# Attention stage of a fused layer on Trainium2: two heads taken in turn, with a score buffer, an output bank and a row-sum bank for each

## The chip, the cores and the metric

The kernel runs on the 8 cores of one Trainium2 chip. Each core works on its own sequence of the batch with the same program; nothing is exchanged between cores. The metric is the time of the slowest core in microseconds (us) on the device. An engine is named as in the profile: PE (TensorE, matmuls), PEld (its weight loads), DVE (VectorE), ACT (ScalarE), POOL (GpSimd) and SP (SyncE, which only issues DMAs here).

## The reference, cut to what matters

One layer: layer norm, causal attention with rotary embedding and grouped heads (32 query heads, 8 key/value heads, head size 128), multiplied by the SiLU of a small mixture of four low-rank experts, and added to the input.

```python
x = L0_attn_hidden_states            # (8, 2048, 4096), one batch entry per core
xn = _layernorm(x, axis=-1)
s = _L0_attn_ref(xn, Wq, Wk, Wv, Wo) # causal attention, 32 heads, 8 kv heads, D = 128
g = _silu(_L0_ffn_ref(xn, A, B, Wr)) # 4 experts of rank 16, top 2
x = x + s * g
# inside the attention, per head:
scores = jnp.einsum('bhqd,bhkd->bhqk', q, k) / math.sqrt(D)
scores = jnp.where(causal, scores, -1e9)
attn = jax.nn.softmax(scores, axis=-1)
out = jnp.einsum('bhqk,bhkd->bqhd', attn, v)
```

## The kernel before, in words

The program has three stages. Stage 1 (lines 232 to 579) normalizes the input and projects it to Q, K and V, which go to DRAM (`QTs`, `KTs`, `Vs`). Stage 2 (lines 597 to 759) is the attention, one head after another, into the SBUF tensor `OTr`. Stage 3 (lines 763 to 821) is the output projection with the gate and the residual. The change touches stage 2 only.

Instructions are recorded by hand in program order with `sch.op(engine, ..., reads, writes)`. Every engine runs its own list in the order in which it was recorded. Where an operation reads or writes a buffer, `_Sched._record` (line 58) adds the waits: on the last writer, and for a write on the last reader of every engine. Only PE skips waits on itself; ACT and DVE wait for their own earlier instruction where two touch the same buffer.

In stage 2 all tensors stand transposed: keys or head size on the 128 partitions, queries in the free dimension. The loops run over 8 groups `g` (one key/value head each), 4 heads `hl` of a group, and 4 query tiles of 512 (`TT`). One pass through the innermost loop is called an iteration here. Query tile `tile` looks at `nsb` = 4 tile + 4 blocks of 128 keys, taken two at a time: `npair` = 2, 4, 6 or 8 pairs. The last two pairs lie on the diagonal, where block columns ahead of `vis` are left out (512, 384, 256 and 128 columns remain) and a 128x128 mask is multiplied in.

For a pair `j` there are four recorded pieces:

- `rec_scores(j)`: two matmuls (L667) into `pt_ps[j % 3]`, a PSUM buffer of two banks. There are three of them.
- `rec_exp(j)`: one exponential over 1024 columns (L683), or two shorter ones on the diagonal (L690) with a mask multiply each on DVE (L698), into `pt_sb[j % 4]`.
- `rec_pv(j)`: two matmuls with V (L713) that accumulate into `ot_ps`, and two with a column of ones (L722) that accumulate the row sums into `denrb_ps`. There is one bank of each.
- `rec_tail`, once per iteration: Ln (L737) and Exp (L739) of the row sums on ACT, which make their reciprocal in `recb`; a matmul (L742) that broadcasts it to 128 partitions, into the row sums' own bank; a copy to `rb_sb` (L744) and the multiply into `OTr` (L748) on DVE.

The order of an iteration: scores 0 and 1; then the tail of the iteration before (it waits in `pending_tail`); then for each `j` the exponential `j`, PV of `j - 3` (`LAG`), scores of `j + 2`; then the PVs that are left. At a group's start SP issues the loads of the next group's K and V (`rec_kv_dma`, lines 622 and 625), then the first two `qt` tiles (`rec_qt`, line 640); each iteration issues the `qt` load of the one after next.

PSUM has 8 banks per core, and stage 2 takes all: 3 x 2 for `pt_ps`, one for `ot_ps`, one for `denrb_ps`.

Of the kernel before, what the change touches and what calls it, by code (L numbers as in the profile page):

```python
# [170 lines left out]
def build_nc(debug=False):  # L171
# [409 lines left out]
    with ExitStack() as p23:  # L581
# [15 lines left out]
        with ExitStack() as p2:  # L597
# [5 lines left out]
            recb = p2.enter_context(nc.sbuf_tensor("recb", [1, TT], BF16))  # L603
            rb_sb = p2.enter_context(nc.sbuf_tensor("rb_sb", [128, TT], F32))

            pt_ps = [p2.enter_context(nc.psum_tensor(f"ptp{i}", [128, 2 * TT], F32)) for i in range(3)]
            ot_ps = p2.enter_context(nc.psum_tensor("otp", [128, TT], F32))
            denrb_ps = p2.enter_context(nc.psum_tensor("denrb", [128, TT], F32))
# [5 lines left out]
            b_recf = _Buf("recf"); b_recb = _Buf("recb"); b_rbsb = _Buf("rb_sb")  # L614
            b_ptps = [sch.new_psum_buf(f"ptp{i}") for i in range(3)]
            b_otps = sch.new_psum_buf("otp")
            b_denrb = sch.new_psum_buf("denrb")
# [12 lines left out]
            for g in range(NKV):  # L630
# [3 lines left out]
                iters = [(g * 4 + hl, tile) for hl in range(4) for tile in range(NTILE)]  # L634
# [10 lines left out]
                for hl in range(4):  # L645
                    h = g * 4 + hl
                    for tile in range(NTILE):
                        qsl = it % 4
                        t0 = tile * TT
                        if it + 2 < len(iters):  # L650
                            rec_qt(it + 2)
                        osl = it % 2
                        nsb = t0 // 128 + 4
                        npair = nsb // 2
                        nblk = nsb

                        def rec_scores(j):
                            par = j % 3
                            for half in range(2):
                                sb = 2 * j + half  # L660
                                S0 = sb * 128
                                vis0 = max(0, S0 - t0)
# [3 lines left out]
                                       r=qt[qsl][:, vis0:TT]:  # L666
                                       t.matmul(o, l, r, start=True, stop=True),  # L667
                                       reads=[b_ktg[gsl], b_qt[qsl]], writes=[b_ptps[par]])

                        rec_scores(0)  # L670
                        if npair > 1:
                            rec_scores(1)
                        while pending_tail:
                            pending_tail.pop(0)()

                        def rec_exp(j):
                            par = j % 3
                            psb = j % 4
                            vis = [max(0, (2 * j + half) * 128 - t0) for half in range(2)]
                            if vis[0] == 0 and vis[1] == 0:  # L680
                                sch.op("sc", lambda s, o=pt_sb[psb][:, 0:2 * TT],
                                       i=pt_ps[par][:, 0:2 * TT]:
                                       s.activation(o, i, AF.Exp, bias=SHIFT_c, scale=ISD_c),  # L683
                                       reads=[b_ptps[par], b_cf], writes=[b_ptsb[psb]])
                            else:
                                for half in range(2):
                                    v0 = half * TT + vis[half]
                                    sch.op("sc", lambda s, o=pt_sb[psb][:, v0:(half + 1) * TT],
                                           i=pt_ps[par][:, v0:(half + 1) * TT]:
                                           s.activation(o, i, AF.Exp, bias=SHIFT_c, scale=ISD_c),  # L690
                                           reads=[b_ptps[par], b_cf], writes=[b_ptsb[psb]])
                            for half in range(2):
                                sb = 2 * j + half
                                if sb * 128 >= t0:
                                    v0 = half * TT + vis[half]
                                    sch.op("ve", lambda v, o=pt_sb[psb][:, v0:v0 + 128],
                                           a=pt_sb[psb][:, v0:v0 + 128], bb=mask01:
                                           v.tensor_tensor(o, a, bb, ALU.mult),  # L698
                                           reads=[b_ptsb[psb], b_const], writes=[b_ptsb[psb]])

                        def rec_pv(j):
                            psb = j % 4
# [3 lines left out]
                            for half in range(2):  # L706
                                sb = 2 * j + half
                                v0 = vis[half]
                                sch.op("pe", lambda t, o=ot_ps[:, v0:TT],
                                       l=vg[gsl][:, sb * 128:(sb + 1) * 128],  # L710
                                       r=pt_sb[psb][:, half * TT + v0:(half + 1) * TT],
                                       st=(first and half == 0), sp=(last and half == 1):
                                       t.matmul(o, l, r, start=st, stop=sp),  # L713
                                       reads=[b_vg[gsl], b_ptsb[psb]], writes=[b_otps])
# [11 lines left out]
                        for j in range(npair):  # L726
                            rec_exp(j)
                            if j >= LAG:
                                rec_pv(j - LAG)
# [174 lines left out]
```

## Time and profile before

| | us |
|---|---|
| Median of the 2 runs shown | 4388.77 (4305.41 and 4472.12) |
| Profiled execution, on the device | 4070.88 |
| Its span, slowest core | 4069.4 (the eight cores: 4040.9 to 4069.4) |
| PE busy in the span | 3478.3 (85%) |
| ACT busy | 1198.5 (29%) |
| DVE busy | 746.1 (18%) |
| The 1024-column exponentials, L683 | 430.7 in 384 instructions |
| The diagonal exponentials, L690 | 301.2 in 512 |
| Ln of the row sums, L737 | 75.0 in 128 |
| Scores, PV and row sums, L667, L713, L722 | 350.3, 360.7 and 359.8 |

The profile is of one execution, and its times are those of the slowest core. Matmuls are pipelined: the duration of one is its latency, and what it costs in a row of others is the distance between their starts. Share of busy time is an average over stages with different limits; the attention stage lies between 1869 and 3127 us of the span. The granted clock of TensorE is given as a share of full speed: 1.00 is 2.4 GHz, 0.50 is 1.2 GHz, and a value between is a mean over a stretch with both.

### The profile page before, as it was taken

Reading aid. Unit: us, or ns where it says so; the run is one execution under the profiler, and the core shown is the slowest. Engines: PE = TensorE matmul, PEld = TensorE weight load, DVE = VectorE, ACT = ScalarE, POOL = GpSimd, SP = SyncE. Lnnn points to the kernel's source line nnn. Section 1 sums busy time; section 2 is a strip of 40 time slices with the busy share of each in tenths; the row PEclk is TensorE's granted clock in tenths of the full one; section 3 lists DMA queues with packets and bytes.
Section 4 is the critical chain, followed back from the end, with each engine's and each line's share of the span. In section 5 each row is a group of like instructions: output and inputs, shape, how many; then the busy total and the mean of one; then the engine's idle time right before and its main releaser. Section 6 shows DMA issues by size and latency. Waiting matters only on the chain.

```text
span 4069.4 us, 39968 instructions; the slowest of 8 cores (4040.9 to 4069.4 us)
## 1 busy us (share of the span) xinstructions
PE 3478.3 (85%) x14886; PEld 1339.7 (33%) x15180; DVE 746.1 (18%) x1462; ACT 1198.5 (29%) x1448; POOL 84.3 (2%) x145
## 2 busy tenths in 40 slices
PE   2588999993689999995787877877888999999998
PEld 0233444441234444441121121211222444444443
DVE  2201111113210111111222222222221111111111
ACT  2100111121101111114676676766775000000000
POOL 1000000000000000000000000000000000000000
PEclk8789999996899999997898898888898999999999
DMA  7432555754342454432000000010000444444442
GB/s 83 74 65 42 93 96 91 114 96 55 54 73 43 94 94 96 92 70 66 24 15 24 23 15 24 10 29 22 15 15 30 103 114 109 109 112 106 117 101 78
DMA packets 130397, 273.32 MB, mean 67 GB/s; under 512 B 40672, under 2 KB 89952, under 8 KB 109536
## 3 DMA queue, kind: packets, MB, share of 16 engines
q0 software_dynamic: 51984, 153.28, 25.2%
q1 hardware_dynamic: 78224, 117.47, 8.0%
q8 instruction: 125, 2.05, 0.2%
q14 instruction: 64, 0.52, 0.1%
HBM read 365.27 MB, written 58.72 MB: 104 GB/s over the span
## 4 chain that ended last, share of the span: by engine, by line
PE 81%; ACT 7%; DVE 4%; issue 4%; DMA 3%; SPq 0%; DVEq 0%; ACTq 0%; POOL 0%; POOLq 0%
PE sqp L523 27%; PE stp L796 22%; PE denrb L722 8%; PE otp L713 8%; PE svp L381 6%; PE ptp L667 5%; ACT pt L683 4%; DMA xsq<-xT 2%; DVE rb_sb L744 1%; DMA qt<-QTs 1%; PE prp L286 1%; ACT xsq L277 1%; PE dlp L803 1%; PE rotp L533 1%; PE midp L496 1%
## 5 line engine op out<-in xcount | busy, mean ns | idle before, releaser
L523 PE MATMUL sqp<-xnT,wg 128*128 128x512 bf16 x5014 | 1114.5, 380 | 9.2 <-DVE mid_sb L500 3.7
L796 PE MATMUL stp<-OTr,wo 128*128 128x512 bf16 x4011 | 892.9, 380 | 6.9 <-DVE OTr L748 2.1
L523 PEld LDWEIGHTS sqp<-xnT,wg 128*128 128x128 bf16 x5120 | 501.1, 98 | 610.9 <-issue 9.8
L796 PEld LDWEIGHTS stp<-OTr,wo 128*128 128x128 bf16 x4096 | 396.1, 98 | 499.5 <-issue 32.9
L667 PE MATMUL ptp<-qt,ktg 128*128 128x512 bf16 (+3 forms) x1241 | 350.3, 386 | 115.0 <-DMA qt<-QTs 65.3
L713 PE MATMUL otp<-pt,vg 128*128 128x512 bf16 (+3 forms) x1242 | 360.7, 372 | 98.2 <-DVE pt L698 71.2
L683 ACT ACTIVATE pt<-ptp,cf_sb 128x1024 bf16<-128x1024 f32 x384 | 430.7, 1183 | 3.7 <-PE denrb L722 1.5
L526 ACT CAST qraw<-sqp 128x1024 bf16<-128x1024 f32 x80 | 81.0, 1012 | 1027.9 <-PE sqp L523 1002.7
L722 PE MATMUL denrb<-pt,const_sb 128*1 128x512 bf16 (+3 forms) x1280 | 359.8, 365 | 1.9
L690 ACT ACTIVATE pt<-ptp,cf_sb 128x512 bf16<-128x512 f32 (+3 forms) x512 | 301.2, 612 | 100.4 <-PE ptp L667 61.8
L807 ACT ACTIVATE gt<-dlp 128x1024 bf16<-128x1024 f32 x64 | 65.5, 1023 | 845.0 <-PE dlp L803 844.9
L381 PE MATMUL svp<-xnT,wg 128*128 128x512 bf16 x1000 | 246.3, 408 | 30.0 <-DVE xnT L344 28.2
L539 DVE TENSOR_TENSOR rotb<-rotb,trig_sb 128x1024 bf16<-128x1024 bf16 x80 | 55.4, 692 | 1010.9 <-ACT rotb L536 1010.9
L810 DVE TENSOR_TENSOR outst<-stp,gt 128x1024 f32<-128x1024 f32 x64 | 78.4, 1225 | 766.0 <-ACT gt L807 766.0
L667 PEld LDWEIGHTS ptp<-qt,ktg 128*128 128x128 bf16 x1280 | 93.9, 102 | 337.2 <-issue 316.9
L698 DVE TENSOR_TENSOR pt<-pt,const_sb 128x128 bf16<-128x128 bf16 x512 | 113.8, 225 | 484.2 <-ACT pt L690 457.5
L713 PEld LDWEIGHTS otp<-pt,vg 128*128 128x128 bf16 x1280 | 88.5, 99 | 316.3 <-issue 288.5
L744 DVE COPY rb_sb<-denrb 128x512 f32<-128x512 f32 x128 | 88.5, 692 | 502.5 <-PE denrb L742 502.5
L286 PE MATMUL prp<-xsq,const_sb 128*1 128x512 bf16 x192 | 54.1, 451 | 142.4 <-ACT xsq L277 142.4
L737 ACT ACTIVATE recf<-denrb 1x512 f32<-1x512 f32 x128 | 75.0, 586 | 289.6 <-PE denrb L722 287.5
L381 PEld LDWEIGHTS svp<-xnT,wg 128*128 128x128 bf16 x1024 | 105.4, 104 | 164.7 <-issue 62.0
L722 PEld LDWEIGHTS denrb<-pt,const_sb 128*1 128x1 bf16 x1280 | 54.6, 81 | 254.6 <-issue 254.6
(75 smaller groups left out, 1131.1 us busy)
## 6 DMA issues: line engine op xcount, KB each, us to landing
wg<-Wblk POOLq DMA_DIRECT2D x96, 1024.0 KB, 10.0
wo<-Wo_blk POOLq DMA_DIRECT2D x32, 1024.0 KB, 11.9
xt<-xT SPq DMA_DIRECT2D x32, 1024.0 KB, 10.7
outT<-outst SPq DMA_DIRECT2D x64, 512.0 KB, 3.8
xsq<-xT POOLq DMA_DIRECT2D x8, 2048.0 KB, 29.7
QTs<-qsp SPq DMA_DIRECT2D x64, 256.0 KB, 6.3
qt<-QTs SPq DMA_DIRECT2D x128, 128.0 KB, 2.3
Vs<-vstag SPq DMA_DIRECT2D x16, 256.0 KB, 6.3
```

What stands on the lines that cost most here:

```text
L286: t.matmul(o, l, r, start=st, stop=sp),
L381: t.matmul(o, l, r, start=st, stop=sp),
L523: t.matmul(o, l, r, start=st, stop=sp),
L526: sch.op("sc", lambda s, o=qraw[ps][:], i=sqp[ps][:]: s.copy(o, i), reads=[b_sqp[ps]], writes=[b_qraw[ps]])
L667: t.matmul(o, l, r, start=True, stop=True),
L683: s.activation(o, i, AF.Exp, bias=SHIFT_c, scale=ISD_c),
L690: s.activation(o, i, AF.Exp, bias=SHIFT_c, scale=ISD_c),
L698: v.tensor_tensor(o, a, bb, ALU.mult),
L713: t.matmul(o, l, r, start=st, stop=sp),
L722: t.matmul(o, l, r, start=st, stop=sp),
L744: sch.op("ve", lambda v, o=rb_sb[:], i=denrb_ps[:]: v.tensor_copy(o, i), reads=[b_denrb], writes=[b_rbsb])
L796: t.matmul(o, l, r, start=st, stop=sp),
```

## The change

Two heads of a group are now taken together (`hp` counts the two pairs of heads, `st_` the head within the pair), and for each query tile the work of both is recorded in turn. One pass through the new inner loop covers one query tile of two heads.

- PSUM: `pt_ps` has two buffers, one per head, in place of three that rotate; `ot_ps` and `denrb_ps` have two banks each, one per head. The total stays 8 banks.
- Order: for each `j` the scores of head 0 and of head 1; at `j` = 0 the two tails of the pass before; the exponentials of both; then PV of `j - 1` for both. PV of the last pair closes the pass. `LAG` is gone.
- `pt_sb`: still four buffers; the slot is (2 j + head) % 4.
- Tail: the same five instructions for head 0 and then for head 1. `recb` is doubled; `recf` and `rb_sb` stay single.
- `qt`: the list of tiles is in the new order, and each pass issues the two loads for the next one. K and V loads are as they were.

The number of matmuls, exponentials, masks, tails and bytes is the same.

```diff
-            recb = p2.enter_context(nc.sbuf_tensor("recb", [1, TT], BF16))
+            recb = [p2.enter_context(nc.sbuf_tensor(f"recb{i}", [1, TT], BF16)) for i in range(2)]
             rb_sb = p2.enter_context(nc.sbuf_tensor("rb_sb", [128, TT], F32))
 
-            pt_ps = [p2.enter_context(nc.psum_tensor(f"ptp{i}", [128, 2 * TT], F32)) for i in range(3)]
-            ot_ps = p2.enter_context(nc.psum_tensor("otp", [128, TT], F32))
-            denrb_ps = p2.enter_context(nc.psum_tensor("denrb", [128, TT], F32))
+            pt_ps = [p2.enter_context(nc.psum_tensor(f"ptp{i}", [128, 2 * TT], F32)) for i in range(2)]
+            ot_ps = [p2.enter_context(nc.psum_tensor(f"otp{i}", [128, TT], F32)) for i in range(2)]
+            denrb_ps = [p2.enter_context(nc.psum_tensor(f"denrb{i}", [128, TT], F32)) for i in range(2)]
...
-                iters = [(g * 4 + hl, tile) for hl in range(4) for tile in range(NTILE)]
+                iters = [(g * 4 + 2 * hp + st_, tile)
+                         for hp in range(2) for tile in range(NTILE) for st_ in range(2)]
...
-                for hl in range(4):
-                    h = g * 4 + hl
+                for hp in range(2):
                     for tile in range(NTILE):
-                        qsl = it % 4
-                        t0 = tile * TT
+                        heads = (g * 4 + 2 * hp, g * 4 + 2 * hp + 1)
+                        qsl2 = (it % 4, (it + 1) % 4)
                         if it + 2 < len(iters):
                             rec_qt(it + 2)
-                        osl = it % 2
+                        if it + 3 < len(iters):
+                            rec_qt(it + 3)
+                        t0 = tile * TT
                         nsb = t0 // 128 + 4
                         npair = nsb // 2
-                        nblk = nsb
...
+                        def rec_scores(j, st_):
+                            par = st_
...
-                        rec_scores(0)
-                        if npair > 1:
-                            rec_scores(1)
-                        while pending_tail:
-                            pending_tail.pop(0)()
...
-                        LAG = 3
+                        def slot_of(j, st_):
+                            return (2 * j + st_) % 4
...
                         for j in range(npair):
-                            rec_exp(j)
-                            if j >= LAG:
-                                rec_pv(j - LAG)
-                            if j + 2 < npair:
-                                rec_scores(j + 2)
-                        for j in range(max(npair - LAG, 0), npair):
-                            rec_pv(j)
-                        def rec_tail(h=h, t0=t0):
-                            rf = recf[0:1, 0:TT]
-                            sch.op("sc", lambda s, o=rf, i=denrb_ps[0:1, :]:
-                                   s.activation(o, i, AF.Ln), reads=[b_denrb], writes=[b_recf])
-                            sch.op("sc", lambda s, o=recb[0:1, :], i=rf:
-                                   s.activation(o, i, AF.Exp, scale=NEG1_c),
-                                   reads=[b_recf, b_cf], writes=[b_recb])
-                            sch.op("pe", lambda t, o=denrb_ps[:], l=ones_row, r=recb[0:1, :]:
-                                   t.matmul(o, l, r, start=True, stop=True),
-                                   reads=[b_const, b_recb], writes=[b_denrb])
-                            sch.op("ve", lambda v, o=rb_sb[:], i=denrb_ps[:]: v.tensor_copy(o, i),
-                                   reads=[b_denrb], writes=[b_rbsb])
-                            sch.op("ve", lambda v, o=OTr[:, h * S + t0: h * S + t0 + TT],
-                                   a=ot_ps[:], bb=rb_sb[:]:
-                                   v.tensor_tensor(o, a, bb, ALU.mult),
-                                   reads=[b_otps, b_rbsb], writes=[b_OTr])
+                            rec_scores(j, 0)
+                            rec_scores(j, 1)
+                            while pending_tail:
+                                pending_tail.pop(0)()
+                            rec_exp(j, 0, slot_of(j, 0))
+                            rec_exp(j, 1, slot_of(j, 1))
+                            if j >= 1:
+                                rec_pv(j - 1, 0, slot_of(j - 1, 0))
+                                rec_pv(j - 1, 1, slot_of(j - 1, 1))
+                        rec_pv(npair - 1, 0, slot_of(npair - 1, 0))
+                        rec_pv(npair - 1, 1, slot_of(npair - 1, 1))
...
+                        def rec_tail(h_=heads, t0=t0):
+                            for st_ in range(2):
+                                rf = recf[0:1, 0:TT]
+                                sch.op("sc", lambda s, o=rf, i=denrb_ps[st_][0:1, :], st_=st_:
+                                       s.activation(o, i, AF.Ln), reads=[b_denrb[st_]], writes=[b_recf])
+                                sch.op("sc", lambda s, o=recb[st_][0:1, :], i=rf, st_=st_:
+                                       s.activation(o, i, AF.Exp, scale=NEG1_c),
+                                       reads=[b_recf, b_cf], writes=[b_recb[st_]])
+                                sch.op("pe", lambda t, o=denrb_ps[st_][:], l=ones_row,
+                                       r=recb[st_][0:1, :], st_=st_:
+                                       t.matmul(o, l, r, start=True, stop=True),
+                                       reads=[b_const, b_recb[st_]], writes=[b_denrb[st_]])
+                                sch.op("ve", lambda v, o=rb_sb[:], i=denrb_ps[st_][:], st_=st_:
+                                       v.tensor_copy(o, i),
+                                       reads=[b_denrb[st_]], writes=[b_rbsb])
+                                sch.op("ve", lambda v, o=OTr[:, h_[st_] * S + t0: h_[st_] * S + t0 + TT],
+                                       a=ot_ps[st_][:], bb=rb_sb[:], st_=st_:
+                                       v.tensor_tensor(o, a, bb, ALU.mult),
+                                       reads=[b_otps[st_], b_rbsb], writes=[b_OTr])
                         pending_tail.append(rec_tail)
-                        it += 1
+                        it += 2
```

## Rows read from the trace of the kernel before

**Rows 1.** The page: its first line.

```profile
span 4069.4 us, 39968 instructions; the slowest of 8 cores (4040.9 to 4069.4 us)
```

**Rows 2.** Stretch table: length, busy time per engine (instructions), granted clock, DMA.

```profile
1869.28:3126.95 1257.67, 1002.78 (x3891) 248.98 (x3968) 288.29 (x768) 882.75 (x1152) 0.00 (x0) 0.89 0.06 19
```

**Rows 3.** Waits in the attention stage: total us, times, longest.

```profile
PE ptp L667 <- DMA qt<-QTs: 65.3, 7, 34.2
```

**Rows 4.** Stretch table: iterations for tiles 2, 3, 0 and 1.

```profile
2039.95:2050.09 10.14, 8.79 (x39) 2.20 (x38) 2.29 (x6) 7.91 (x10) 0.00 (x0) 1.00 0.05 15
2050.09:2063.21 13.12, 11.61 (x50) 2.98 (x49) 2.29 (x6) 10.32 (x12) 0.00 (x0) 1.00 0.04 11
2063.21:2069.42 6.21, 3.02 (x15) 0.83 (x14) 2.16 (x6) 3.55 (x6) 0.00 (x0) 0.90 0.07 21
2069.42:2077.13 7.71, 6.40 (x25) 1.58 (x26) 2.28 (x6) 5.76 (x8) 0.00 (x0) 0.86 0.05 18
```

**Rows 5.** Order of time, tile 2: start, us, engine, line, operation, count, idle.

```profile
2039.95 1.04 PE L667 MATMUL ptp<-qt,ktg 128*128 128x512 bf16 x4
2040.12 0.59 ACT L737 ACTIVATE recf<-denrb 1x512 f32<-1x512 f32 x1 [1.48 <-PE denrb L722]
2040.80 0.72 ACT L739 ACTIVATE recb<-recf,cf_sb 1x512 bf16<-1x512 f32 x1
2041.42 4.45 ACT L683 ACTIVATE pt<-ptp,cf_sb 128x1024 bf16<-128x1024 f32 x4
2041.66 0.37 PE L742 MATMUL denrb<-recb,const_sb 1*128 1x512 bf16 x1 [0.67 <-ACT recb L739]
2042.14 0.69 DVE L744 COPY rb_sb<-denrb 128x512 f32<-128x512 f32 x1 [2.85 <-PE denrb L742]
2042.75 0.59 PE L667 MATMUL ptp<-qt,ktg 128*128 128x512 bf16 x2 [0.18 <-ACT pt L683]
2042.93 0.69 DVE L748 TENSOR_TENSOR OTr<-otp,rb_sb 128x512 bf16<-128x512 f32 x1
...
2044.22 0.59 PE L713 MATMUL otp<-pt,vg 128*128 128x512 bf16 x2
2044.74 0.59 PE L722 MATMUL denrb<-pt,const_sb 128*1 128x512 bf16 x2
...
2048.61 0.55 PE L713 MATMUL otp<-pt,vg 128*128 128x512 bf16 x2
...
2049.57 0.34 PE L713 MATMUL otp<-pt,vg 128*128 128x256 bf16 x2
```

**Rows 6.** Order of time, tile 0.

```profile
2064.68 2.52 ACT L690 ACTIVATE pt<-ptp,cf_sb 128x512 bf16<-128x512 f32 x4
...
2066.80 1.06 DVE L698 TENSOR_TENSOR pt<-pt,const_sb 128x128 bf16<-128x128 bf16 x4
...
2067.49 0.54 PE L713 MATMUL otp<-pt,vg 128*128 128x512 bf16 x2 [2.20 <-DVE pt L698]
```

**Rows 7.** Groups by shape: count, busy us, mean ns; idle before, releasers.

```profile
L690 ACT ACTIVATE pt<-ptp,cf_sb 128x512 bf16<-128x512 f32 x128 | 97.7, 763 | 73.8 <-PE ptp L667 61.8 <-PE denrb L722 11.9
...
L690 ACT ACTIVATE pt<-ptp,cf_sb 128x384 bf16<-128x384 f32 x128 | 85.8, 670 | 12.5 <-ACT pt L690 0.7
```

**Rows 8.** Stretch table: seams, the stretch behind one, tile-2 iterations of 11.68 us.

```profile
2040.99:2044.22 3.23, 1.88 (x9) 0.56 (x9) 1.38 (x2) 3.23 (x4) 0.00 (x0) 1.00 0.00 0
2063.94:2067.49 3.55, 0.37 (x1) 0.12 (x2) 1.88 (x5) 2.99 (x6) 0.00 (x0) 1.00 0.13 37
1920.68:1932.36 11.68, 10.28 (x38) 2.37 (x37) 2.28 (x6) 8.13 (x10) 0.00 (x0) 0.85 0.04 13
1921.72:1924.95 3.23, 1.88 (x8) 0.56 (x8) 1.38 (x2) 3.23 (x4) 0.00 (x0) 0.99 0.00 0
1924.95:1928.35 3.40, 3.40 (x10) 0.71 (x9) 0.00 (x0) 2.73 (x4) 0.00 (x0) 0.51 0.00 0
3060.68:3072.36 11.68, 10.18 (x39) 2.37 (x38) 2.29 (x6) 8.13 (x10) 0.00 (x0) 0.85 0.03 11
```

## What the change is predicted to do

> **What bounds the kernel now.** I read the page's first line for the size, the stretch table (busy time and granted clock per stretch) for the attention stage, the waits inside that stage, the stretch table again for single iterations, the instructions in order of time around the seams between iterations, and last the stretch table for what the clock does behind the seams. The reader is to see that only the attention stage is touched, that no engine in it is full, which seams leave TensorE idle, and when the clock falls.
>
> The profiled execution spans 4069.4 us [rows 1]. The attention stage, from the first score matmul to the last OTr multiply, is 1257.67 us of it, with ScalarE busy 882.75 us (70%) and a mean granted clock of 0.89 [rows 2]. The stage is 32 heads of four iterations, one per query tile. At seven group starts TensorE waited for `qt`, 65.3 us in all, the longest 34.2 us [rows 3], which lies before the first score; so 31.1 us are inside the stage and the heads take (1257.67 - 31.1) / 32 = 38.3 us each, 76.7 us per two heads.
>
> A tile-2 iteration takes 10.14 us and a tile-3 iteration 13.12 us, at a granted clock of 1.00 (2.4 GHz); tiles 0 and 1 take 6.21 and 7.71 us at 0.90 and 0.86 [rows 4]. In the middle of a tile TensorE has no stall: PV at 2044.22, row sums at 2044.74, so 0.52 us per pair of 512-column matmuls. At a seam the tail (Ln, Exp, broadcast) stands between: the broadcast stands idle 0.67 us for `recb`, and the next scores 0.18 us for a freed `ptp` [rows 5]. Tile 0 is nearly all latency: its first PV waited 2.20 us for masks [rows 6].
>
> **The change, part by part.** Same matmuls, exponentials, tails and DMAs (two `qt` loads per unit where one went per iteration; on SP's queue they stand at a group start behind the same two K/V loads as before, so I leave those 31 us as they are). Only order and buffers change: two heads run in turn, each with one `ptp` in place of three shared ones, and PV follows one step behind in place of three. I call one tile of two heads a unit and work it out in us from its first score matmul.
>
> *Inside a tile.* Four 512-column scores take 1.04 us to the end of the last, some 0.22 apart; a pair takes 0.52, so a change of kind costs about 0.1 [rows 5]. A step of both heads is 0.98 (scores) + 4 x 0.525 = 3.08 us, against 2 x 3 x 0.525 = 3.15. Score j+1 of the first head needs its own exponential j: 0.1 + 1.18 + 0.15 (the first of the four that start at 2041.42 ends 2042.60; scores follow at 2042.75) = 1.43 us, while TensorE has 0.44 + 0.1 + 2.1 = 2.64 us of other work. The lost third `ptp` costs nothing here: ScalarE needs 2 x 1.09 (four in 4.45 us [rows 5]) in 3.08.
>
> *The seam.* Here the new order is dearer: both tails stand on ScalarE ahead of the new unit's exponentials. Ln to Exp is 0.68 us [rows 5] and Exp takes 0.72; the second Ln overwrites the one `recf`, so it starts when the first Exp has ended, 1.49 after the first Ln; the second Exp runs 2.17 to 2.89, and the first new exponential starts at 2.79 (0.62 after an Exp's start, as 2040.80 to 2041.42). The first head's last row sums are issued 0.53 before the unit ends, so the first Ln starts at -0.36. TensorE: scores 0 to 0.98; first broadcast 1.18; second 2.67; first exponential 2.43 to 3.61, so the next scores of head one at 3.76; second exponential ends at 4.70, so those of head two at 4.85; first PV 5.3. VectorE (copy 0.69, multiply 0.79 after it [rows 5], twice) has freed both `otp` by then. Of these 5.3 us TensorE works 2.4.
>
> *The end of a unit.* First diagonal pair: scores 0.85, PV and sums 0.96 a head (2048.61 to 2049.57); second pair 0.53 a head [rows 5]. The exponentials of the first pair are 0.763 + 0.670 [rows 7], 1.47 with gaps; four take 2.52 [rows 6], so the second pair 1.05. The second pair's scores of head two wait 0.35 us for head two's first exponentials. From there to the end: 0.17 + 0.35 + 0.27 + 1.91 + 1.06 = 3.76.
>
> *The units at full clock.* Tile 2: 5.3 + 2.1 + 2 x 3.08 + 2.95 + 3.76 = 20.3 (two iterations before: 20.28). Tile 3, two steps more: 26.4 (26.24). Tile 1, two steps less: 14.1 (15.4). Tile 0: first exponentials end at 3.9 and 5.3, second scores at 4.05 and 5.45, PV 5.65 to 7.55, last exponential 7.35, its masks 0.55 and two hand-overs later 8.2, end 8.7 (12.4). Sum 69.5 per two heads. The overlap pays in tiles 0 and 1 alone; in tiles 2 and 3 what it hides at the unit's end goes back at the seam.
>
> *The clock.* In tile 0 TensorE is busy 0.37 of 3.55 us [rows 8], and behind it the clock falls (the 0.90 and 0.86 of rows 4). At the tile-2 seam it is busy 1.88 of 3.23 us and the clock holds in the one head; in another, with the same 1.88, it then stands at 0.51 (nearly all at 1.2 GHz) for 3.40 us and the iteration takes 11.68, so 1.54 us for one fall. Eight of 32 tile-2 iterations are like that, the first from 1920.68, the last from 3060.68 [rows 8]. Counted in the same way the new seam is busy 0.37 + 0.37 + 0.6 + 0.6 = 1.9 in the 4.3 us from 0.98 to 5.3, emptier than the one that fell in one head of four, fuller than tile 0. I take three falls in four, at 2.0 us each (a short fall 1.54; tile 1's 0.86 means 2.2 us at half speed; one twice as long as the short one costs 3): 3 x 0.75 x 2.0 = 4.5 per two heads. Tile 0's PV, 2.96 us, costs at most 2.9 more at half speed; I take 2.0. Together 69.5 + 6.5 = 76.0 against 76.7: -0.7 x 16 = -11 us. At seven group starts the tails run while `qt` is waited for; there the first exponential waits for its scores alone, 1.9 us sooner than above and 1.0 sooner in the old order: -0.9 x 7 = -6. The last tail of all is one longer: +1.5. **Sum: -16 us**, 4070.88 to about 4055.
>
> *The bounds.* Falls in tile 0 alone, 71.5: -83 - 6 = -89 us. No fall at all, 69.5: -121. Three sure falls at 3 us and 2.9 in tile 0, 81.4: +75 - 6 = +69.
>
> The Trainium skill, "TensorE: Matmul & The Clock Gate", section "A second HAM failure mode: psum-queue depth-cycling", tells of a kernel in which short idles between groups of matmuls, the matmuls themselves at full speed, were enough to make the clock swing between its levels. Taken as it stands every seam falls, and the sum would be the upper bound. The 11.68 us iteration agrees; the 10.14 us one, with the same idles, does not.
>
> **The rivals.** (a) *The clock holds at the seams*: -89 us, 2.0 to 2.2% faster. For it: the tile-2 seam held in 24 of 32 heads. Against: the new one is emptier. (b) *The clock falls at every seam and stays down.* It decides the other way (+81 us, 2%) from where two heads take 82.1 us, 6.1 more than forecast; a step of both heads takes some 2.6 us more at half speed, so that is two or three steps more at 1.2 GHz. For it: the low clock behind tile 0 reaches through tile 1 (0.86). Stays three times the short one give 3 x 4.6 + 2.9 = 16.7 over the 69.5, +152 - 6 = +146 us. Against: in the 11.68 us iteration the clock was back as soon as TensorE had run full steps, and the units of tiles 2 and 3 consist of these. [...] (c) *The seam is less serial than I have it*, 0.1 to 0.7 us in each of 64: 6 to 45 us less, still no change.
>
> **How the numbers follow.** About 2% is what a measurement of this kernel can tell from no change. Forecast and (c): 0.70; (a): 0.20; (b): 0.10. So faster 0.20, same 0.70, slower 0.10. The profiled execution (4070.88) stands 7.2% below the median of the two runs shown, 4388.77, which lie at 4305 and 4472: executions differ by more than this change does. I put the difference on the median: 4388.77 - 16 = 4373. The range has to hold both levels: from 4070.88 - 89, about 3980 (the clock holds, at the profiled level), to 4388.77 + 69, about 4458; what lies outside is (b), and (a) without any fall.
>
> **What would show it.** Right: tile-2 units of 20 to 23 us and tile-0 units of 9 to 11; the second broadcast some 1.5 us behind the first; more stretches at 0.50 behind the seams of tiles 1 to 3; less wait of PV for masks; ScalarE busy as before, near 883 us. Wrong: units of tiles 2 and 3 clearly under 20 and 26 us (the seam overlaps), a stage clock above 0.93 (rival a) or below 0.80 (rival b).

## The result

| | before | after |
|---|---|---|
| Median of all runs, us | 4167.33 (10 runs, 4067.4 to 4472.12) | 4049.89 (11 runs, 4041.75 to 4561.03) |
| Ratio of the two kernels, 95% interval | 1 | 0.9943 (0.993 to 0.9956) |
| Profiled execution, us | 4070.88 | 4049.89 |
| Attention stage of its slowest core, us | 1257.67 [rows 2] | 1242.56 |
| Granted clock in that stage | 0.89 [rows 2] | 0.87 |

The changed kernel is 0.57% faster: real, but within the 2% that was called no change. Executions of either kernel come in a fast group, which alone the ratio compares, and a slower one, in which the four cores of a die show a lower granted clock (in the slowest of the changed kernel four cores at 0.81 to 0.82, the other four at 0.93); of the ten of the kernel before five lie between 4067 and 4073 us, and the two shown before the prediction, 4305 and 4472, are not among them.

The span of the profiled executions fell by 4069.4 - 4048.4 = 21.0 us. The stage holds 15.1 of them; 5.8 lie ahead of it, in work that was not changed (another core is the slowest, core 2 in place of core 0). The page of the changed kernel, its first line and the line of busy PE:

```profile
span 4048.4 us, 40626 instructions; the slowest of 8 cores (4024.6 to 4048.4 us)
PE 3515.9 (87%) x15180; PEld 1347.0 (33%) x15180; DVE 747.4 (18%) x1462; ACT 1212.2 (30%) x1448; POOL 84.6 (2%) x145
```

The stretch table of the changed kernel (length, busy time of PE, PEld, DVE, ACT and POOL with instructions, granted clock, DMA share, GB/s): the stage; a unit (one query tile of two heads) for tile 2 at full clock, one for tile 2 with a fall, one each for tiles 3, 0 and 1; the one unit of tile 1 and the one of tile 3 that ran at full clock; the seam of the first two units, from the last of the first four scores to the first PV; and the stretch behind the seam of the second.

```profile
1863.52:3106.08 1242.56, 1027.70 (x3968) 256.67 (x3968) 289.64 (x768) 896.32 (x1152) 0.00 (x0) 0.87 0.07 19
2826.08:2846.38 20.30, 17.27 (x76) 4.68 (x75) 4.58 (x12) 16.19 (x21) 0.00 (x0) 1.00 0.04 14
2976.92:2998.76 21.84, 18.80 (x76) 4.69 (x74) 4.57 (x12) 16.19 (x21) 0.00 (x0) 0.92 0.04 13
2998.76:3026.25 27.49, 24.62 (x100) 6.36 (x98) 4.57 (x12) 20.98 (x25) 0.00 (x0) 0.94 0.03 10
3026.25:3037.01 10.76, 7.45 (x28) 1.75 (x26) 4.47 (x12) 7.27 (x13) 0.00 (x0) 0.68 0.08 26
2961.74:2976.92 15.18, 12.75 (x51) 3.23 (x51) 4.58 (x12) 11.56 (x16) 0.00 (x0) 0.89 0.07 19
...
2187.95:2202.35 14.40, 11.29 (x52) 3.10 (x51) 4.57 (x12) 11.66 (x17) 0.00 (x0) 1.00 0.06 19
2379.00:2405.14 26.14, 23.18 (x100) 6.24 (x99) 4.57 (x12) 20.67 (x25) 0.00 (x0) 1.00 0.03 11
...
2827.06:2831.36 4.30, 1.89 (x8) 0.60 (x8) 2.77 (x4) 4.13 (x5) 0.00 (x0) 1.00 0.01 2
2977.90:2982.20 4.30, 1.89 (x8) 0.60 (x8) 2.77 (x4) 4.13 (x5) 0.00 (x0) 1.00 0.00 0
2982.20:2985.60 3.40, 3.40 (x9) 0.33 (x7) 0.00 (x0) 1.54 (x2) 0.00 (x0) 0.51 0.00 0
```

Set beside the iterations of [rows 4]: two for tile 2 were 20.28 us, and the unit takes 20.30 where the clock holds. Two for tile 0 were 12.4 us, the unit takes 10.76, though its clock is 0.68. The seams of the two tile-2 units are alike to the hundredth (1.89 us busy of 4.30), and behind one of them the clock falls. The fall is the rule: on this core, of the 48 units of tiles 1 to 3, the three shown at 1.00 (14.40, 20.30 and 26.14 us) are all that ran at full clock, and in the other 45 the clock goes to 0.50 within the first 6 us. Over all eight cores it does so in 321 of 384 such units. The stage of the slowest core has 62 such stretches where the kernel before has 42.

The same seam in order of time (start, us, engine, line, operation, count, idle before): 

```profile
2825.65 0.59 ACT L737 ACTIVATE recf<-denrb 1x512 f32<-1x512 f32 x1 [0.88 <-PE denrb L714]
...
2826.08 1.04 PE L667 MATMUL ptp<-qt,ktg 128*128 128x512 bf16 x4
...
2827.14 0.59 ACT L737 ACTIVATE recf<-denrb 1x512 f32<-1x512 f32 x1
2827.19 0.37 PE L743 MATMUL denrb<-recb,const_sb 1*128 1x512 bf16 x1
...
2828.44 4.45 ACT L676 ACTIVATE pt<-ptp,cf_sb 128x1024 bf16<-128x1024 f32 x4
...
2828.68 0.37 PE L743 MATMUL denrb<-recb,const_sb 1*128 1x512 bf16 x1 [1.12 <-ACT recb L739]
...
2829.77 0.59 PE L667 MATMUL ptp<-qt,ktg 128*128 128x512 bf16 x2 [0.72 <-ACT pt L676]
...
2830.86 0.59 PE L667 MATMUL ptp<-qt,ktg 128*128 128x512 bf16 x2 [0.50 <-ACT pt L676]
2831.29 0.59 PE L705 MATMUL otp<-pt,vg 128*128 128x512 bf16 x2
```

The second Ln starts 1.49 us after the first, the first of the new unit's exponentials 2.79 us after the first Ln, the first PV 5.21 us after the first score. And the waits in the stage (total us, times, longest), the first line of the kernel before, the others of the changed one:

```profile
PE otp L713 <- DVE pt L698: 71.2, 32, 2.3
```

```profile
PE denrb L743 <- ACT recb L739: 66.7, 68, 1.1
PE ptp L667 <- DMA qt<-QTs: 61.2, 7, 32.6
...
PE otp L705 <- DVE pt L691: 9.1, 6, 1.8
```

The wait of PV for masks, 2.20 us in the one tile-0 iteration of [rows 6], is nearly gone: 9.1 us over the whole stage in place of 71.2. The group starts are as in [rows 3]: 28.6 of the 61.2 us lie inside the stage.

### The profile page after: what moved, and what is told of

Same layout as the page of the kernel before. It is cut to its first block, busy times and chain, and to the rows that moved or that the text cites. A ratio compares the mean times of both kernels' runs of the same rounds, so it can differ in the third digit from the quotient of the medians.

```text
span 4048.4 us, 40626 instructions; the slowest of 8 cores (4024.6 to 4048.4 us)
## 1 busy us (share of the span) xinstructions
PE 3515.9 (87%) x15180; PEld 1347.0 (33%) x15180; DVE 747.4 (18%) x1462; ACT 1212.2 (30%) x1448; POOL 84.6 (2%) x145
## 4 chain that ended last, share of the span: by engine, by line
PE 81%; ACT 9%; issue 4%; DMA 3%; DVE 3%; SPq 0%; ACTq 0%; DVEq 0%; POOL 0%; POOLq 0%
PE sqp L523 27%; PE stp L798 22%; PE denrb L714 7%; PE otp L705 7%; PE ptp L667 6%; PE svp L381 6%; ACT pt L683 3%; ACT pt L676 2%; DMA xsq<-xT 2%; PE prp L286 1%; ACT recf L737 1%; DMA qt<-QTs 1%; ACT xsq L277 1%; PE dlp L805 1%; PE rotp L533 1%
## 5 line engine op out<-in xcount | busy, mean ns | idle before, releaser
L667 PE MATMUL ptp<-qt,ktg 128*128 128x512 bf16 (+3 forms) x1280 | 344.5, 381 | 165.9 <-DMA qt<-QTs 61.2
L676 ACT ACTIVATE pt<-ptp,cf_sb 128x1024 bf16<-128x1024 f32 x384 | 439.1, 1194 | 128.2 <-PE ptp L667 126.2
L705 PE MATMUL otp<-pt,vg 128*128 128x512 bf16 (+3 forms) x1280 | 387.7, 388 | 10.1 <-DVE pt L691 9.1
L714 PE MATMUL denrb<-pt,const_sb 128*1 128x512 bf16 (+3 forms) x1280 | 373.6, 376 | 0.0
L705 PEld LDWEIGHTS otp<-pt,vg 128*128 128x128 bf16 x1280 | 96.8, 102 | 240.4 <-issue 204.3
L384 ACT CAST qraw<-svp 128x1024 bf16<-128x1024 f32 x16 | 16.2, 1012 | 318.8 <-PE svp L381 318.8
```

## The experiments

The theory: the overlap pays in tiles 0 and 1; at each seam two tails in a row on ScalarE hold back the first exponential, TensorE stands, and the clock falls behind it. The rivals: the lost third score buffer, or PV one step behind, sets the seam; the clock is a bystander. The runs of e1 to e3 shared one chip and their runs of the kernel before, so did e4 to e7, and e8 and e9. Ratios are to the kernel before. A repeat below means that score matmuls whose result already stands in its buffer are done again.

**e1: keep TensorE busy at the seam.** The function that repeats the second head's first scores is handed to the tail:

```diff
+                            if tile == 0 and j == 1:
+                                for _ in range(5):
+                                    rec_scores(j, 0)
                             rec_scores(j, 1)
                             while pending_tail:
-                                pending_tail.pop(0)()
+                                pending_tail.pop(0)(lambda: rec_scores(0, 1))
...
                                        reads=[b_const, b_recb[st_]], writes=[b_denrb[st_]])
+                                if again is not None:
+                                    for _ in range((3, 1)[st_]):
+                                        again()
```

> Edit: the changed kernel, with score matmuls of the second head repeated (same result into the same buffer) in the idle time of the seam, three pairs behind the first broadcast and one behind the second, and in tile 0 five repeats of the first head's second pair. Nothing is left out; 8 to 16 matmuls more per unit. Theory (idle TensorE at the seam lets the clock fall, and the fall is what costs): the stretches at 0.50 in the attention stage go from some 57 to 15 or fewer, units of tiles 2 and 3 come near 20.3 and 26.4 us, and the kernel gets faster though it does more: 3950 to 3985 us, ratio to before 0.97 to 0.98. Rival 1 (the seam costs only its serial chain, the clock is a bystander): units stay at 21.8 and 27.6, 4040 to 4060 us, ratio 0.993 to 0.999. Rival 2 (the repeats get in the way of the chain): slower than the changed kernel, ratio above 0.997.

Measured: ratio 0.9818 (0.9796 to 0.984). Against 0.9943 that is 1.25%, some 51 us, gained by matmuls whose results nobody needs. The stretch table: the stage, a tile-2 unit and its seam.

```profile
1862.36:3055.75 1193.39, 1053.08 (x4632) 304.98 (x4632) 291.07 (x768) 899.05 (x1152) 0.00 (x0) 0.98 0.07 20
1957.68:1978.43 20.75, 19.10 (x84) 5.31 (x82) 4.57 (x12) 16.30 (x21) 0.00 (x0) 1.00 0.00 1
1958.65:1963.20 4.55, 3.52 (x15) 1.12 (x15) 2.77 (x4) 4.02 (x5) 0.00 (x0) 1.00 0.00 0
```

The clock of the stage is 0.98; what is left of the falls lies at the stage's start and behind the seven group starts. The unit is 0.45 us longer than 20.30, the repeats' own price: head two's first exponential waits 0.35 us for them. The clock is no bystander. The ratio just missed the expected 0.97 to 0.98. What went back: some 20 us for the repeats' price in tiles 1 to 3, and 10.8 us at the group starts, where the waits for `qt` inside the stage were 39.4 us in place of 28.6.

**e2: one tail of two.** The second head's Ln and Exp are left out, and its result is scaled wrongly.

```diff
-                                sch.op("sc", ... AF.Ln ...)
-                                sch.op("sc", ... AF.Exp, scale=NEG1_c ...)
+                                if st_ == 0:
+                                    sch.op("sc", ... AF.Ln ...)
+                                    sch.op("sc", ... AF.Exp, scale=NEG1_c ...)
...
-                                       r=recb[st_][0:1, :], st_=st_:
+                                       r=recb[0][0:1, :], st_=st_:
```

> Edit: the changed kernel without the second head's Ln and Exp; its broadcast takes the first head's reciprocal, so every second head is scaled wrongly. Theory (two tails in a row on ScalarE set the seam): the first exponential of a unit starts 1.49 us sooner at the 57 seams that are not behind a group start, so 85 us from the chain, and 0 to 70 more because a shorter idle lets the clock fall less often: 3895 to 3965 us, ratio to before 0.957 to 0.975. Rival (the seam is set by the lost third score buffer or by PV one step behind, and ScalarE's tail runs beside it): at most 20 us, 4030 to 4050 us, ratio 0.99 to 0.995.

Measured: ratio 0.9646 (0.9623 to 0.9669), as the theory has it. In order of time, a tile-2 seam, and the stretch table of its unit and of the stage:

```profile
2031.13 1.04 PE L667 MATMUL ptp<-qt,ktg 128*128 128x512 bf16 x4
...
2032.00 4.46 ACT L676 ACTIVATE pt<-ptp,cf_sb 128x1024 bf16<-128x1024 f32 x4
...
2034.85 0.59 PE L705 MATMUL otp<-pt,vg 128*128 128x512 bf16 x2
```

```profile
1869.91:2977.10 1107.19, 945.14 (x3968) 247.96 (x3968) 287.38 (x768) 811.50 (x1024) 0.00 (x0) 0.94 0.07 21
2031.13:2049.98 18.85, 17.13 (x76) 4.63 (x74) 4.58 (x12) 14.92 (x19) 0.00 (x0) 1.00 0.05 15
```

First PV 3.72 us after the first score in place of 5.21, unit 18.85 in place of 20.30: the 1.45 to 1.49 us that one tail takes on ScalarE, all of it on the path. The buffers and the lag were as in the changed kernel, so they do not set the seam. The shorter seam also lifts the clock of the stage from 0.87 to 0.94: all sixteen tile-2 units of this core ran at 1.00, where one had.

**e3: the kernel before with two score buffers.**

```diff
-            pt_ps = [... for i in range(3)]
+            pt_ps = [... for i in range(2)]
...
-                            par = j % 3
+                            par = j % 2
```

> Edit: the kernel before, one head after another, with two score buffers in place of three. Theory (the third buffer is of use only at a seam: there scores j+2 of tiles 1 to 3 would wait for exponential j in place of j-1): the middle of a tile stays at 0.525 us per pair of matmuls; the first PV comes about 1.1 us later in 96 iterations, so 4150 to 4190 us, ratio 1.02 to 1.03. Rival (the third buffer also keeps the middle of a tile going): 8 full steps more hit per head at 0.3 us or above, over 4220 us, ratio above 1.035. Rival (it was never needed): ratio 1.00.

Measured: ratio 1.028 (1.025 to 1.031). The stretch table of core 4 (span 4159.2 us), an iteration for tile 2 and one for tile 3, and the scores of j = 2 in order of time:

```profile
2029.60:2042.41 12.81, 10.43 (x39) 2.44 (x37) 2.29 (x6) 8.14 (x10) 0.00 (x0) 0.87 0.04 10
2042.41:2056.74 14.33, 11.72 (x50) 3.02 (x49) 2.29 (x6) 10.44 (x12) 0.00 (x0) 1.00 0.03 9
```

```profile
2032.40 0.59 PE L667 MATMUL ptp<-qt,ktg 128*128 128x512 bf16 x2 [0.72 <-ACT pt L683]
```

Tile 3 is 1.2 us longer than in [rows 4], about the 1.1 expected: at the seam, where scores 2 now wait. Tile 2 loses that and a fall of the clock (0.87). So in the old order the third buffer was worth 2.8%, at the seams, the falls behind them included. That the second head takes its place there in the new order is argued: no run has the new order with a third buffer.

**e4: keep TensorE busy in the kernel before.**

```diff
-                        def rec_scores(j):
-                            par = j % 3
+                        def rec_scores(j, par=None):
+                            par = j % 3 if par is None else par
...
+                        rec_scores(0, 2)
                         while pending_tail:
                             pending_tail.pop(0)()
+                        if tile == 0:
+                            for _ in range(5):
+                                rec_scores(0, 2)
```

> Edit: the kernel before, one head after another, with score matmuls repeated into the score buffer that is idle at the time: one pair ahead of the broadcast in every iteration, five pairs more in tile 0. Nothing is left out. Theory (the clock costs as much in the old order as in the new one): falls remain only at the group starts; tile 0 about 5.8 us, tile 1 7.0, tile 2 10.14, tile 3 13.12, so 36.0 us per head against 38.3, 74 us less: 3985 to 4015 us, ratio 0.980 to 0.987; then with the clock kept the two orders are equal within 10 us. Rival (the two-head order is the better one once its clock is kept): the old order gains under 30 us, ratio above 0.992.

Measured: ratio 0.9867 (0.9849 to 0.9885), at the upper edge of the range. The stretch table: the stage, and one head (tiles 1, 2, 3, then 0 of the next).

```profile
1858.99:3072.09 1213.10, 1062.70 (x4544) 296.19 (x4544) 288.15 (x768) 880.74 (x1152) 0.00 (x0) 0.98 0.07 19
2017.05:2024.54 7.49, 6.32 (x29) 1.68 (x28) 2.28 (x6) 5.73 (x8) 0.00 (x0) 1.00 0.09 31
2024.54:2034.68 10.14, 9.22 (x41) 2.39 (x40) 2.29 (x6) 7.91 (x10) 0.00 (x0) 1.00 0.05 15
2034.68:2047.80 13.12, 12.21 (x53) 3.18 (x52) 2.29 (x6) 10.31 (x12) 0.00 (x0) 1.00 0.03 10
2047.80:2053.55 5.75, 4.93 (x27) 1.87 (x26) 2.15 (x6) 3.55 (x6) 0.00 (x0) 1.00 0.06 19
```

36.5 us a head, 0.5 more than expected, all of it in tile 1 (7.49 for 7.0). The clock cost the old order too: 1.3%. With the clock kept in both, the two-head order is ahead by 0.9867 - 0.9818, half a per cent or some 20 us (8 to 31 by the two intervals): "equal within 10 us" was probably too low. The repeats have a price in either kernel, so this is not the worth of the order alone.

**e5, e6, e7: a tail that is off the path.** From e2 follows what a better kernel would do: take the tail from between the exponentials. Row sums made with a matrix of ones stand on all partitions, so the broadcast and its copy go; a copy frees the output bank at once; only Ln stays at the seam. The first part of the new tail is recorded at `j` = 0 ahead of the exponentials, the second at `j` = 1 behind them.

```diff
+    ones_mat = const_sb[:, 448:576]
...
-                                sch.op("pe", lambda t, o=denrb_ps[st_][0:1, v0:TT],
-                                       l=ones_col,
+                                sch.op("pe", lambda t, o=denrb_ps[st_][:, v0:TT],
+                                       l=ones_mat,
...
+                        def rec_tail1():
+                            for st_ in range(2):
+                                sch.op("sc", ... o=rec[st_][:], i=denrb_ps[st_][:] ... AF.Ln ...)
+                                sch.op("ve", ... o=ot_sb[st_][:], i=ot_ps[st_][:]: v.tensor_copy(o, i), ...)
...
+                        def rec_tail2(h_=heads, t0=t0):
+                            for st_ in range(2):
+                                sch.op("sc", ... o=rec[st_][:], i=rec[st_][:] ... AF.Exp, scale=NEG1_a ...)
+                                sch.op("ve", ... o=OTr[...], a=ot_sb[st_][:], bb=rec[st_][:] ... ALU.mult ...)
```

> Edit: the changed kernel with a tail that is off the path: row sums by a 128x128 matrix of ones, so that they stand on all partitions and need no broadcast matmul and no copy; at the seam only Ln (ScalarE) and a copy of the output bank to SBUF (VectorE), which free both banks; Exp and the multiply behind the exponentials of the second step. Theory (the seam is the serial chain on ScalarE ahead of the first exponential): first PV 3.9 us after the first score in place of 5.3, 57 seams, 80 us from the chain, and up to 70 from the clock: 3890 to 3960 us, ratio 0.957 to 0.975. Rival (PV's lag of one step sets the seam): under 30 us less, ratio above 0.985.

> Edit: the kernel of e5 with two repeats of the second head's first score pair at the seam. Theory: the clock holds behind the seams of tiles 1 to 3; units near 7.4 to 8, 12.7, 18.9 and 25.0 us, stage about 1055 to 1080: 3860 to 3895 us, ratio 0.950 to 0.958, faster than e5. Rival (with the shorter seam the clock holds by itself): equal to e5 within 5 us.

> Edit: the kernel before, one head after another, with the tail of e5. Theory (hand schedule): first PV at 3.65 us in place of 4.27 in tiles 1 to 3, at 3.15 in place of 4.27 in tile 0, 3.0 us per head: 3960 to 3990 us, ratio 0.973 to 0.981. If two heads in turn are worth anything with a short tail, e5 is the faster of the two by 20 us or more; rival: they are equal.

Measured: e5 0.942 (0.9407 to 0.9432); e6 0.9426 (0.9413 to 0.9438); e7 0.9645 (0.9632 to 0.9658). The stretch tables of the stage, of e5, then of e6, then of e7:

```profile
1870.92:2897.62 1026.70, 791.73 (x3840) 352.57 (x3840) 284.39 (x768) 874.20 (x1152) 0.00 (x0) 0.95 0.08 23
```

```profile
1864.16:2896.53 1032.37, 827.97 (x4096) 369.09 (x4096) 284.16 (x768) 878.50 (x1152) 0.00 (x0) 0.97 0.08 23
```

```profile
1867.49:2986.95 1119.46, 831.33 (x3840) 341.62 (x3840) 292.46 (x768) 867.18 (x1152) 0.00 (x0) 0.94 0.07 21
```

e5 is the fastest kernel here, 5.8% ahead of the kernel before, and the best use of two heads in turn: the same tail in the old order (e7) is 2.4% slower (0.9645 / 0.942). e6 was expected to be faster than e5 and is not; its rival came true. Behind the shorter seam the clock holds by itself: in e5 all sixteen tile-2 units ran at 1.00. The repeats lift the clock of the stage from 0.95 to 0.97, in tile 0 above all, and cost in tiles 1 to 3 what that gives. Both e5 and e7 came out faster than expected, by more than the seam can explain; e5's seam in order of time shows where from:

```profile
2471.98 1.03 PE L668 MATMUL ptp<-qt,ktg 128*128 128x512 bf16 x4
...
2475.65 0.59 PE L706 MATMUL otp<-pt,vg 128*128 128x512 bf16 x2
...
2476.09 0.59 PE L715 MATMUL denrb<-pt,const_sb 128*128 128x512 bf16 x2
...
2476.52 0.59 PE L706 MATMUL otp<-pt,vg 128*128 128x512 bf16 x2
```

The first PV comes 3.7 us after the first score, as in e2 and near the 3.9 expected; but pairs of matmuls stand 0.43 us apart, not 0.52 as in [rows 5].

**e8, e9: the matrix of ones alone.** Of the diff above the matrix and the row-sum matmul, nothing else, in the kernel before (e8) and in the changed kernel (e9).

> Edit: the kernel before with a 128x128 matrix of ones as the weights of the row-sum matmul in place of one column; tail and order as they were (Ln still reads one row). It does the same number of columns. Open from e5: pairs of matmuls stand 0.43 us apart there, 0.52 in the kernel before. Theory A (the weight load beside a one-column load is not taken ahead, some 0.1 us at each change to and from a row sum): pairs go to 0.43 to 0.44, 3 to 4.5 us per head in tiles 1 to 3: 3930 to 3980 us, ratio 0.966 to 0.978. Theory B (e5's closer pairs come from its order or its tail): pairs stay at 0.52, ratio 1.00.

> Edit: the same in the changed kernel, tail unchanged; against e5 it lacks only the tail off the path. Theory A: pairs at 0.43, units some 2 us (tile 2) and 2.7 us (tile 3) shorter, seam unchanged at 5.3 us to the first PV and emptier by comparison, so the clock falls as often as in the changed kernel or more: 3930 to 3975 us, ratio 0.966 to 0.977, and e5 is 90 to 140 us faster than this by its seam and its clock. Theory B: as the changed kernel, ratio 0.994, and all of e5's gain is its tail.

Measured: e8 0.9782 (0.9761 to 0.9802), e9 0.9794 (0.9778 to 0.9809). In order of time, PE and its weight loads (PEld): a row sum of the kernel before in the middle of a tile, whose first matmul starts at 2044.74 [rows 5], and the scores behind it; then the same place in e8.

```profile
2044.74 0.09 PEld L722 LDWEIGHTS denrb<-pt,const_sb 128*1 128x1 bf16 x2 [0.42 <-issue]
2044.95 0.38 PE L722 MATMUL denrb<-pt,const_sb 128*1 128x512 bf16 x1
2045.26 0.11 PEld L667 LDWEIGHTS ptp<-qt,ktg 128*128 128x128 bf16 x2 [0.44 <-issue]
2045.26 0.28 PE L667 MATMUL ptp<-qt,ktg 128*128 128x256 bf16 x1
```

```profile
2040.44 0.59 PE L714 MATMUL otp<-pt,vg 128*128 128x512 bf16 x2
2040.66 0.31 PEld L723 LDWEIGHTS denrb<-pt,const_sb 128*128 128x128 bf16 x2
2040.88 0.59 PE L723 MATMUL denrb<-pt,const_sb 128*128 128x512 bf16 x2
```

With 128 columns the weight load of the row sum starts 0.22 us ahead of its matmul, beside the one that runs, and the pair follows after 0.44 us. With one column the first load of the pair stands at the start of its own matmul (2044.74, 0.42 us idle), and so does the 128-column load behind the pair (2045.26, 0.44 us idle). The second one-column load is done by 2044.83, ahead of its matmul at 2044.95. So what is not taken ahead is a load with another number of columns than the one before it: the matmuls stand 0.21 us apart inside the pair and 0.31 at its end. Theory A holds; e8 is at the edge of its range (the stage 1166.22 us against 1257.67). e9 is a little above its range. The stretch table of its stage:

```profile
1862.16:3045.11 1182.95, 936.31 (x3968) 382.69 (x3968) 289.40 (x768) 898.68 (x1152) 0.00 (x0) 0.85 0.07 20
```

The clock is 0.85, lower than the changed kernel's 0.87, which costs part of the gain. A likely reason, less work in front of the same seam, is not shown: in e8 the same edit shortens the work too, and the clock of its stage is 0.92 where the kernel before had 0.89. With closer pairs the two-head order has lost its lead over the old one (0.9794 and 0.9782); e5 differs from e9 by the tail alone. So of the 5.2 hundredths of the kernel before's time by which e5 is ahead of the changed kernel (0.9943 - 0.942), 1.5 come from closer pairs (0.9943 - 0.9794) and 3.7 from the new tail, at the seam and in the clock behind it.

## Why the prediction was right, and where it was wrong

**The number: the step that failed.** The sum gave 4055 us; the profiled execution took 4049.89, and the ratio 0.9943 is -23 us where the sum had -16. Put on record was 4373, and that is wrong by 8%: the failed step is the one in which the difference was put on the median of the two runs shown, 4388.77, in place of the 4070.88 of the profiled execution. The prediction itself noted the 7.2% between the two levels, and took them for a spread. The durations of the sum came from the profiled execution, whose eight cores lay within 0.7% of each other [rows 1], and so its time was the level to add to; five of the ten executions of the kernel before lie within 0.1% of it. The step also turned a forecast of slightly faster into a number above all five of these.

**Inside a tile: right, with a term too large.** The sum has no wait for a third score buffer in the middle of a tile, and there is none: all 75 waits of scores for a 1024-column exponential, 46.2 us in the stage, lie 3 to 5 us into a unit, at the seam. e3 shows what the third buffer was for, the seam of the old order. A step of both heads was put at 3.08 us and takes 2.92 (26.14 - 20.30, halved). The 0.1 us at a change of kind was right as a number but charged at each change: it belongs to a change between 128 and one weight column, as e8 shows, and between scores and PV, both of 128 columns, there is none (2830.86 and 2831.29, 0.43 us for a pair).

**The seam: right.** Second Ln 1.49 us after the first, first exponential at 2.79 after the first Ln, first PV at 5.21 (5.3), the second broadcast 1.49 behind the first (2827.19 and 2828.68; "some 1.5"). Busy 1.89 of 4.30 us, as counted. e2 shows that it is the chain on ScalarE.

**The units at full clock: right.** Tile 1 takes 14.40 us (14.1), tile 2 20.30 (20.3), tile 3 26.14 (26.4). That tile 2 agrees to the hundredth is luck: the steps are shorter than in the sum, and what lies around them is 0.3 us longer, as tile 1 shows. No tile-0 unit of this core ran at full clock; in e1 nine did, and took 8.8 us, repeats included (8.7). With one fall tile 2 takes 21.84, again 1.54 us more. The means over the 16 units of each kind, group-start waits left out, are 10.6, 15.6, 21.8 and 27.6 us, 75.6 together, against 76.0.

**The clock: right in size, by two errors that nearly cancel; shown as a cause by e1.** 75.6 - 69.5 = 6.1 us per two heads, the sum had 6.5 (the 69.5 is the sum's own, since its tile 0 was not seen at full clock in this kernel). The falls were put at three in four seams and 2.0 us each. The clock fell in 45 of 48 units, and the means lie 1.2, 1.5 and 1.5 us above the units at full clock: more falls, each cheaper. The stage clock went from 0.89 to 0.87 even though tile 0 stalls once for two heads and no longer once for each. Rival (a) would have been 0.93 or more and rival (b) under 0.80; neither came. Rival (c), a less serial seam, fell with the 1.49 and 2.79 us. The section of the Trainium skill that was cited, "A second HAM failure mode: psum-queue depth-cycling" in "TensorE: Matmul & The Clock Gate", is borne out as a mechanism by e1: matmuls at full speed, idles of a microsecond or so between them, and a clock that swings. That every seam falls was the prediction's own reading of it, and 45 of 48 is close to that; yet the cost of each was so small that the upper bound, +69 us, was far off. Why three units were spared is open.

**The 7 us between -16 and -23.** Some 4 of the 7 are the choice of core. Read core by core, the stage took 1256.3 us in the mean of the eight cores before and 1236.5 after, 19.8 less, while the time ahead of it differs by up to 22 us between the cores of one execution (1847.5 to 1869.3 before). The 15.1 of the table is the stage on the slowest cores alone. The interval of the ratio is 18 to 28 us, and 19.8 lies in it; the rest is not told from noise.

## What to carry to other kernels

In this kernel overlapping two independent chains moved the stall rather than removing it, because both share one engine at the seam. In such a case list what stands in that engine's queue ahead of the first useful instruction, and take the part that nobody waits for (here Exp, multiply, broadcast) out of there. Where short idles of TensorE recur, read the granted clock behind them before anything else; one trial with repeated matmuls tells what the clock costs, and a shorter seam may then do without them (e6). Where matmuls alternate between weights, as PV and row sums do here, the same number of columns in both spares the waits for their loads (e8). And add a predicted difference to the time of the execution from which the durations came.

## What was not expected of the hardware

A weight load was not taken ahead of a running matmul where the number of columns changed from 128 to one (128x1, 81 ns) or back. Over the stage of the changed kernel, at full clock, some 500 one-column loads behind another one-column load start 0.21 us ahead of their matmul, and matmuls of 512 columns stand 0.215 us apart there; some 500 behind a 128-column load start with their matmul, and the distance is 0.31. So pairs of 512-column matmuls stood 0.52 us apart, and 0.43 with a 128x128 matrix of ones for the same columns. In the kernel before this is worth 2.2%, its higher clock included (e8). The Trainium skill, "TensorE: Matmul & The Clock Gate", section "Step-by-step: what each phase is for", says that weight loads are pulled ahead of matmuls in flight where row groups don't conflict or the background weights are the target. The trace agrees for loads of equal width (0.21 to 0.22 us ahead) and shows an exception where the width changes, which the section does not name. Why a change of width differs, and whether widths between one and 128 do the same, was not tried.

And the clock can be bought: with 664 matmuls more on the core (15844 against 15180) the changed kernel became 1.25% faster (e1).
